# Four residual graph layers: the last bias as a TensorE product, its parts split on ScalarE and VectorE, later weight waits and a new sequence of calls

### What does this kernel compute?

```python
def L0(X, A):                        # two-hop attention transition
    Xw = X @ Wv + bv
    e = leaky_relu((Xw @ aw[:d, 0])[:, None, :] + (Xw @ aw[d:, 0])[:, :, None] + ab[0], 0.2)
    alpha = A * exp(e)
    T = alpha / (alpha.sum(-1, keepdims=True) + 1e-12)
    H = 0; Xk = X
    for k in range(3):
        H = H + Xk @ Wk[k] + bk[k]
        Xk = T @ Xk
    return relu(H)

def L1(X, A):                        # 8 heads of 32
    Xp = einsum('bnd,hdk->bhnk', X, Wp) + bp
    Xc = einsum('bhnk,hjk->bhnj', Xp, C)
    attn = tanh(A[:, None] * einsum('bhnj,bhmj->bhnm', Xc, Xp))
    return relu(heads_side_by_side(einsum('bhnm,bhmk->bhnk', attn, Xp)))

def L2(x, A):
    q, k, v = x @ W_qk.T (halves), x @ W_v.T
    w = softmax(sum(q @ k.T / 8 * A, -1, keepdims=True), axis=1)
    return w * v

def L3(x, A):
    x = relu(A @ (x @ W1) + b1)
    x = relu(A @ (x @ W2) + b2)
    return A @ (x @ W3) + b3

for L in (L0, L1, L2, L3):
    x = layernorm(x + L(x, adj))     # eps 1e-5
```

### What does the change do?

The last layer's bias is loaded as three rows beside those of the first block, split by ScalarE (`bias_hi`) and VectorE (`bias_lo`), and put into the output's half bank by one product of ones with it ahead of each `c_s3`; `c_out` then adds to it. The broadcast load and GpSimd's `c_x3b` and `split_bias` go. For the last lane `x3` itself is added by the product with the identity, as `yb` was. The warming products stand in three places, the waits for weights 3, 5 and 6 stand before their first users, GpSimd writes its constants ahead of the statistics' constant parts, and the sequences of calls of TensorE, ScalarE and VectorE are other ones over their whole length, of which the diff shows the parts around these edits.

```diff
--- before.py
+++ after.py
@@ -182,9 +182,8 @@
         aw_c, bv_c, bp_c, b1_c, b2_c, ab_c = (at.take(*shape) for shape in COLUMNS)
         z_bias = sb("z_bias", [P, 2])
         z_const = sb("z_const", [P, 1])
-        bias_raw = sb("bias_raw", [P, D])
-        bias_rows = sb("bias_rows", [P, D], F32R)
-        b3_rows = sb("b3_rows", [P, D])
+        bias_raw = sb("bias_raw", [P, 2 * D])
+        bias_rows = sb("bias_rows", [P, 2 * D], F32R)
         c_t = sb("c_t", [P, C, P])
         ident = sb("ident", [P, P])
         ones = sb("ones", [P, P])
...
 
                 sp.wait_ge(bias_zeroed, 1)
                 for p0 in (0, DH):
-                    sp.dma_start(bias_raw[p0:p0 + 3, :], bk[:, 0:D]).then_inc(bias_loaded, 16)
-
-            def load_b3():
-                sp.dma_start(b3_rows[:], bk[0:1, D:2 * D].broadcast_to([P, D])).then_inc(b3_loaded, 16)
+                    sp.dma_start(bias_raw[p0:p0 + 3, :], bk).then_inc(bias_loaded, 16)
 
             def load_c():
...
-            load_b3()
...
                     pe.wait_ge(h_ready[2], t.at(1))
 
-                high_rows(t.half(b, 1), t.h2_hi, b, W_S3, D, True)
+                pe.matmul(t.half(b, 0), ones_r[:], bias_rows[:, D:2 * D], start=True, stop=False,
+                          skip_group_check=True)
+                high_rows(t.half(b, 1), t.h2_hi, b, W_S3, D, False)
 
...
-            def c_x3b(t, b):
-
-                pe.wait_ge(x3b_ready, t.at(G, b + 1))
-                pe.matmul(t.half(b, 0), ident[:], t.yb[:, b, :], start=False, stop=False, skip_group_check=True)
+            def c_x3(t, b):
+
+                pe.wait_ge(x_ready[2], t.at(1))
+                pe.matmul(t.half(b, 0), ident[:], t.x3[:, b, :], start=False, stop=False, skip_group_check=True)
 
             def c_out(t, b):
 
                 pe.wait_ge(s_ready[3], t.at(G, b + 1))
-                pe.matmul(t.half(b, 0), t.adj[:, b, :], t.s[:, b, :], start=not t.last, stop=True,
+                pe.matmul(t.half(b, 0), t.adj[:, b, :], t.s[:, b, :], start=False, stop=True,
                           skip_group_check=True).then_inc(o_mm, 1)
 
...
-            def has_bias_rows():
-
-                pe.wait_ge(bias_ready, 1)
+            def has_bias_rows(n):
+
+                pe.wait_ge(bias_ready, n + 1)
...
             warm(WARM[0])
-            warm(WARM[1])
-            warm(WARM[2])
             has_weights(0, 0)
             a_xw1(l0, 0, [0])
             a_xw1(l0, 1, [0])
+            warm(WARM[1])
             has_weights(0)
             a_xw1(l0, 0, [1])
             a_xw1(l0, 1, [1])
             start()
             start_bias()
+            warm(WARM[2])
             has_weights(1)
             a_y2(l0, 0)
             a_y2(l0, 1)
             a_y2(l1, 0)
+            a_y2(l1, 1)
             has_consts()
+            a_si(l0)
             a_xw1(l1, 0)
+            a_si(l1)
+            has_bias_rows(0)
             has_weights(2)
-            a_si(l0)
-            a_y2(l1, 1)
-            has_bias_rows()
             a_xw0(l0, 0)
-            a_si(l1)
             a_xw0(l0, 1)
             a_rsum(l0)
             a_xw0(l1, 0)
+            a_rsum(l1)
             a_rt(l0)
             a_xw1(l1, 1)
-            a_rsum(l1)
...
-            b_qkv(l1, 1)
-            has_weights(6)
-            has_weights(5)
...
+            has_weights(5)
             c_h1(l0)
...
+            has_weights(6)
+            c_s2(l0)
+            c_s2_lo(l0)
+            c_ax(l1)
             c_h2(l0)
             c_ak(l3)
-            c_ax(l1)
...
+            c_s3_lo(l0, 0)
             has_weights(7)
+            has_bias_rows(1)
             c_s3(l0, 1)
-            c_h1(l1)
-            c_s3_lo(l0, 0)
+            c_h1_lo(l1)
             c_s3_lo(l0, 1)
-            c_h1_lo(l1)
...
-            c_x3b(l3, 0)
+            c_x3(l3, 0)
             c_s3_lo(l3, 0)
...
+            def bias_hi(n):
+
+                act.wait_ge(bias_loaded, 16 * 2)
+                half = slice(n * D, (n + 1) * D)
+                act.activation(bias_rows[:, half], bias_raw[:, half], copy).then_inc(bias_hi_ready, 1)
...
             split_weights(2)
+            bias_hi(0)
             a_y2(l0)
             a_y2(l1)
             a_exp(l0)
+            xa_hi(l2)
+            split_weights(3)
             a_exp(l1)
-            xa_hi(l2)
...
-            split_weights(4)
             a_tanh(l0, 1)
+            start()
+            split_weights(7)
             has_biases()
             a_tanh(l1, 1)
...
+            def bias_lo(n):
+
+                dve.wait_ge(bias_hi_ready, n + 1)
+                low, half = slice(DH, 2 * DH), slice(n * D, (n + 1) * D)
+                dve.tensor_tensor(bias_rows[low, half], bias_raw[low, half], bias_rows[low, half].bitcast(F32),
+                                  ALU.subtract).then_inc(bias_ready, 1)
...
             def c_sum(t, b):
 
-                dve.wait_ge(x3b_ready, t.at(G, b + 1))
+                dve.wait_ge(x_ready[2], t.at(1))
                 dve.wait_ge(o_mm, t.at(G, b + 1))
-                dve.tensor_tensor(t.yo[:, b, :], t.bank(b)[:, 0:D], t.yb[:, b, :], ALU.add).then_inc(y_ready[3], 1)
+                dve.tensor_tensor(t.yo[:, b, :], t.bank(b)[:, 0:D], t.x3[:, b, :], ALU.add).then_inc(y_ready[3], 1)
...
             lo_of_weights(0, 0)
+            lo_of_weights(0, 1)
             xa_lo(l0, [1])
-            lo_of_weights(0, 1)
             lo_of_weights(1, 0)
             start()
             lo_of_weights(1, 1)
+            start_bias()
+            z_constant()
             lo_of_weights(1, 2)
             xa_lo(l1)
+            bias_lo(0)
             lo_of_weights(2)
-            start_bias()
-            z_constant()
             a_z(l0)
+            a_z(l1)
             a_alpha(l0)
-            a_z(l1)
+            a_alpha(l1)
...
-            def split_bias():
-
-                pool.wait_ge(bias_loaded, 16 * 2)
-                pool.tensor_copy(bias_rows[:], bias_raw[:]).then_inc(bias_hi_ready, 1)
-
-                pool.wait_ge(bias_hi_ready, 1)
-                low = slice(DH, 2 * DH)
-                pool.tensor_tensor(bias_rows[low, :], bias_raw[low, :], bias_rows[low, :].bitcast(F32),
-                                   ALU.subtract).then_inc(bias_ready, 1)
-
...
-            def c_x3b(t, b):
-
-                pool.wait_ge(b3_loaded, 16)
-
-                pool.wait_ge(x_ready[2], t.at(1))
-                pool.tensor_tensor(t.yb[:, b, :], t.x3[:, b, :], b3_rows[:], ALU.add).then_inc(x3b_ready, 1)
...
+            start()
             eps_parts()
-            start()
-            split_bias()
             norm_scale(0, l0)
```

More of the change, by code:

```diff
@@ L282, in build @@
         s_ready = [None, None, sem("s2_ready"), sem("s3_ready")]
-        x3b_ready = sem("x3b_ready")
         o_mm = sem("o_mm")
@@ L741, in _ @@
             a_xw0(l1, 0)
+            a_rsum(l1)
             a_rt(l0)
             a_xw1(l1, 1)
-            a_rsum(l1)
             a_ty2(l0)
+            a_y2(l2, 0)
             a_rt(l1)
-            a_y2(l2, 0)
+            a_y2(l2, 1)
             a_tz(l0)
-            a_y2(l2, 1)
+            a_ty2(l1)
             a_xw0(l1, 1)
-            has_c()
-            a_ty2(l1)
             a_si(l2)
+            a_tz(l1)
             a_y2(l3, 0)
-            a_tz(l1)
             a_y2(l3, 1)
@@ L758, in _ @@
             a_rsum(l2)
-            a_si(l3)
             a_xw1(l2, 0)
+            has_weights(3)
             a_xpt(l0)
             a_xpt_lo(l0)
+            a_rt(l2)
+            a_xw1(l2, 1)
+            a_si(l3)
+            has_c()
+            a_xct(l0)
             a_x1t(l1)
-            has_weights(3)
-            a_xw1(l2, 1)
-            a_rt(l2)
+            a_xp(l0)
+            a_xw0(l2, 0)
             a_xpt(l1)
             a_xpt_lo(l1)
-            a_xp(l0)
-            a_xct(l0)
-            a_xw0(l2, 0)
             a_ty2(l2)
+            a_rsum(l3)
             a_xp(l1)
-            a_rsum(l3)
             a_xct(l1)
-            a_rt(l3)
             a_xw0(l2, 1)
@@ L779, in _ @@
             a_scores(l0, l1, 0)
+            a_rt(l3)
             a_xw1(l3, 0)
             a_xw1(l3, 1)
+            a_ty2(l3)
             a_xw0(l3, 0)
-            a_ty2(l3)
             a_scores(l0, l1, 1)
@@ L793, in _ @@
             a_xh(l0)
-            a_xpt_lo(l2)
             a_x1t(l3)
             a_xh(l1)
-            a_xp(l2)
+            a_xpt_lo(l2)
             a_xpt(l3)
@@ L800, in _ @@
             a_xct(l2)
-            b_x2t(l0)
+            a_xp(l2)
             a_xp(l3)
             a_xct(l3)
+            b_x2t(l0)
+            a_scores(l2, l3, 0)
             has_weights(4)
             b_qkv(l0, 0)
-            a_scores(l2, l3, 0)
             b_qkv_lo(l0, 0)
@@ L809, in _ @@
             b_qkv_lo(l0, 1)
+            a_scores(l2, l3, 1)
             b_x2t(l1)
             c_ak(l0)
-            a_scores(l2, l3, 1)
-            b_qkv(l1, 0)
             c_wt(l0)
-            b_qkv_lo(l1, 0)
-            b_qkv(l1, 1)
```

(219 more changed lines are left out.)

1 line of the change is left out of this document (removed).

### What does the profiler show before the change?

One profiled execution on the slowest core, in us unless ns is written; L12 is line 12 of the kernel. 1 busy time (PEld: TensorE's weight loads), 2 busy tenths in 40 slices (PEclk: granted clock), 3 DMA queues, 4 the chain that ended last, 5 costly groups with the idle time before them and its releaser, 6 DMA issues.

```text
span 116.0 us, 2479 instructions; the slowest of 8 cores (113.7 to 116.0 us)
## 1 busy us (share of the span) xinstructions
PE 107.6 (93%) x952; PEld 99.7 (86%) x952; DVE 81.4 (70%) x218; ACT 62.3 (54%) x142; POOL 23.2 (20%) x44
## 2 busy tenths in 40 slices
PE   5999699999999999999999988799999999999950
PEld 5999699989999989898888876689999899998720
DVE  0230905829987228698997897999899774768992
ACT  2431423527619540797682778267488819869210
POOL 6000400002020002002202000602223100299280
PEclk9999959999999999999999999999999999999999
DMA  1999996850000000000000000000000000011124
GB/s 51 198 265 329 296 198 73 211 203 6 0 8 0 0 0 6 0 0 8 0 0 0 6 0 0 0 0 6 3 0 0 0 6 0 0 45 45 45 90 136
DMA packets 5606, 6.48 MB, mean 56 GB/s; under 512 B 854, under 2 KB 4316, under 8 KB 5596
## 3 DMA queue, kind: packets, MB, share of 16 engines
q1 hardware_dynamic: 5164, 5.81, 18.3%
q10 hardware_dynamic: 432, 0.53, 2.1%
HBM read 5.29 MB, written 1.05 MB: 55 GB/s over the span
## 4 chain that ended last, share of the span: by engine, by line
PE 61%; DVE 16%; issue 12%; POOL 5%; ACT 4%; POOLq 0%; DVEq 0%
PE ps L683 7%; PE ps L375 6%; PE ps L377 5%; PE ps L376 5%; PE ps L566 4%; DVE space L1179 4%; DVE stats L1160 4%; PE ps L497 3%; PE ps L541 3%; PE ps L519 3%; PE ps L410 3%; DVE space L1293 2%; POOL space L1505 2%; PE ps L426 2%; PE ps L434 2%
## 5 line engine op out<-in xcount | busy, mean ns | idle before, releaser
L1474 POOL TENSOR_TENSOR rs<-mv,neg_half 128x2 f32<-128x2 f32 (+1 forms) x20 | 14.7, 733 | 80.1 <-DVE mv L1169 79.9
L375 PE MATMUL ps<-w_hi,split 128*128 128x256 f32 (+1 forms) x48 | 15.6, 324 | 0.9 <-ACT w_hi L919 0.9
L924 ACT ACTIVATE space<-ps 128x512 f32<-128x512 f32 x20 | 11.8, 598 | 7.3 <-PE ps L497 3.5
L1179 DVE TENSOR_SCALAR space<-space,mv,rs 128x256 f32<-128x256 f32 x30 | 12.8, 461 | 2.5 <-POOL rs L1474 2.4
L396 PE MATMUL ps<-w_lo,split 128*128 128x256 f32 (+1 forms) x48 | 14.5, 321 | 0.0
L377 PE MATMUL ps<-w_hi,split 128*128 128x256 f32 (+1 forms) x48 | 14.2, 295 | 0.0
L376 PE MATMUL ps<-w_lo,split 128*128 128x256 f32 (+1 forms) x48 | 14.1, 294 | 0.0
L397 PE MATMUL ps<-w_hi,split 128*128 128x256 f32 (+1 forms) x48 | 13.4, 299 | 0.0
L924 ACT ACTIVATE split<-ps 128x512 fp32r<-128x512 f32 x12 | 7.2, 600 | 8.5 <-PE ps L417 4.4
L1160 DVE BATCH_NORM_STATS2 stats<-space 128x6 f32<-128x256 f32 x30 | 11.5, 416 | 0.2
L977 ACT ACTIVATE space<-space 128x1024 f32<-128x1024 f32 x8 | 8.2, 1054 | 4.8 <-DVE space L1261 4.8
(11 more groups left out here) (98 smaller groups left out, 236.3 us busy)
## 6 DMA issues: line engine op xcount, KB each, us to landing
w_raw<-in_wraw SPq DMA_DIRECT2D x5, 256.0 KB, 9.6
space<-in_x SPq DMA_DIRECT2D x4, 256.0 KB, 5.7
out<-space SPq DMA_DIRECT2D x8, 128.0 KB, 1.7
space<-in_xT SPq DMA_DIRECT2D x3, 256.0 KB, 7.2
space<-in_aT SPq DMA_DIRECT2D x4, 128.0 KB, 6.7
w_raw<-in_wraw SPq DMA_DIRECT2D x1, 384.0 KB, 9.1
wv_cols<-in_wvT ACTq DMA_DIRECT2D x1, 262.5 KB, 6.5
w_raw<-in_wraw ACTq DMA_DIRECT2D x2, 128.0 KB, 4.2
```

The lines of the kernel that those rows point to most:

```text
L375: pe.matmul(dst, left[1], right[0], start=start, stop=False, skip_group_check=True)
L924: act.activation(dst, t.bank(bank), copy).then_inc(ready, 1)
L1179: op = dve.tensor_scalar(dst[:, b, :], y[:, b, 0:D], t.mv[n][:, b, 0:1], t.rs[n][:, b:b + 1], ALU.subtract, ALU.mult)
L1474: pool.tensor_tensor(t.rs[n][:, part], t.mv[n][:, part, 1], neg_half[:, part], ALU.pow)\
```

### What were the times without the change?

| | |
|---|---|
| time, median of 3 (lowest, highest) | 117.41 us (116.33, 118.24) |
| profiled execution: its time | 118.0 us |
| profiled execution: span of the slowest core | 116.0 us |
| spans of the eight cores | 114.0, 114.1, 113.9, 113.8, 113.9, 113.7, 115.0, 116.0 us |
| mean granted TensorE clock of the eight | 0.996, 0.990, 0.999, 1.000, 1.000, 0.993, 0.984, 0.985 |
| busy, slowest core: TensorE | 107.6 us (93%) |
| VectorE | 81.4 us (70%) |
| ScalarE | 62.3 us (54%) |
| GpSimd | 23.2 us (20%) |
| bytes moved by DMA | 6.48 MB, nearly all before 26 us |

### What happened to the run time?

Faster: a run takes 1.6% less time than it did.

| | before | after |
|---|---|---|
| time, median of 20 runs | 117.88 us (116.33 to 119.22) | 115.51 us (115.02 to 129.04) |
| ratio | | 0.984 (0.981 to 0.987) |
| span, slowest core of the profiled execution | 116.0 us | 113.7 us |
| spans of the eight cores | 113.7 to 116.0 us | 112.6 to 113.7 us |

What follows compares the result with a forecast made beforehand. TensorE was taken to bound the kernel, nearly throughout after the first phase. The terms -0.3 - 0.8 - 1.2 + 0.95 - 0.3 - 0.3 = -1.95 us took 117.4 to 115.4 us, range 113.4 to 117.8 us.

Steps and rivals of the forecast that it cites:

- Constants first: At the start: the statistics tile's two fills move behind GpSimd's constants, so the warming pieces begin about 0.3 us earlier.
- The gap filled: Ahead of the first row products with the second weight: the last warming part fills TensorE's 0.81 us gap, gaining about 0.8 us.
- side work: Bias splits on ScalarE and VectorE: about 0.4 us each, said to have room there.
- The fall gone: After the gap, clock 0.79 from 12 to 16 us: without the fall 1.6 us return, three chances in four, counted 1.2 us.
- Eight bias products: In the saturated last phase: eight added products of 256 columns, 0.12 us each, cost 0.95 us together.
- GpSimd's additions gone: In the tail: eight additions, 5.8 us mostly beside the path, go; an inverse root queued behind them may come 0.3 us sooner.
- new sequence: In the middle: the new order may close some small gaps of TensorE or open others; a guessed gain of 0.3 us.

### Why was the prediction right in its time, and where its steps missed?

The change was predicted to take the kernel from 117.4 to 115.4 us, and it took it from 117.88 to 115.51 us, ratio 0.984 (0.981 to 0.987). **The main cause is twofold: TensorE no longer stands idle at about 12 us, where a gap of 0.87 us was followed by a fall of its clock on the slowest core, and a second wait of TensorE, of up to 1.0 us at 26 us, which would have kept most of this gain, is gone too.** With the warming products put back in front, and all else of the change kept, the clock fell on seven of eight cores of the profiled execution and the kernel took 117.62 us, ratio 1.004: the whole gain was gone. With only two edits to the kernel before, the warming products in three places and ScalarE's split of the sixth weights (weights 6) two calls later, it took 115.47 us, ratio 0.985: the whole gain was there. The first of them alone gave 116.81 us, the second alone 117.32 us.

Step by step:

- *Constants first: 0.3 us sooner.* The first warming product started at 1.20 us where it had started at 1.35 us. Right in kind, half the size; and the kernel with the two edits alone, which still started at 1.35 us, took 115.47 us, so no part of it is seen in the time.
- *The gap filled: 0.8 us.* On the slowest core the gap was 0.87 us and went; the first product with the second weight came at 12.07 us, not 12.98 us. On the six cores without a fall the gap had only been 0.36 us. This step failed for them: the prediction read one core and took its gap for everybody's. What made it long there was GpSimd: its subtraction for the bias rows held VectorE's last four columns of the second weight, 680 ns where they take 158 ns alone. With that split moved to ScalarE and VectorE and all warming still in front, the gap was 0.4 us on every core of the profiled execution and no clock fell there. The prediction had counted these splits as side work.
- *The fall gone: 1.2 us, as three chances in four of 1.6 us.* It went on all eight cores of the profiled execution. From the first product with the second weight to the end, cores of the kernel before took 103.0 us with a fall against 101.7 us without, so its price was 1.3 us; where only the sixth weights' split was moved, it was 102.9 us against 101.4 to 101.8 us. The price had been read as 1.6 us, too high; weighed with the chance, the term of 1.2 us came out near by that weighing and not by its reading.
- *Eight bias products: 0.95 us more.* This term was too large. Without them the kernel took 114.89 us, so they cost about 0.6 us. The count of 0.12 us each took the whole of it to reach the end. TensorE shows no idle where they stand, so what took up the other third is open.
- *GpSimd's additions gone: 0.3 us, new sequence: 0.3 us.* The step failed in what it left out. The sequence held the second cause: ScalarE's split of the sixth weights waited 1.28 us for its load, with an evacuation behind it that TensorE needed, 1.01 us. This was on four cores of the kernel before, those with the earliest first product, and so it bound as soon as the late cores caught up: with the warming products alone moved, six cores had it and the kernel took 116.81 us, where 116.2 us had been expected. The profile's page and the trace of the slowest core can't show it, since that core came late enough to find the weights there; the trace of an earlier core does.

What the rest of the change is worth can be bounded. Since the two edits alone reach 115.47 us and the whole change 115.51 us, the bias through TensorE, GpSimd's relief and all the other new order come to nothing within the runs' spread. With 0.6 us paid for the bias products, the rest gives about as much back. One part that the trace shows is VectorE's last operation of the norms, which GpSimd's additions had slowed; this group of the kernel before and after, slowest core (busy us, mean ns):

```profile
L1179 DVE TENSOR_SCALAR space<-space,mv,rs 128x256 f32<-128x256 f32 x30 | 12.8, 461 | 2.5 <-POOL rs L1474 2.4
```

```profile
L1190 DVE TENSOR_SCALAR space<-space,mv,rs 128x256 f32<-128x256 f32 x30 | 11.1, 405 | 1.4 <-POOL rs L1487 1.4
```

It took 1.7 us less in all. Four of them took about twice their time, each beside one of GpSimd's additions, as here in the kernel before; the pair at 80.16 us has no addition beside it:

```profile
74.81 0.72 POOL L1505 TENSOR_TENSOR space<-space,b_rows 128x256 f32<-128x256 f32 x1
74.88 1.13 DVE L1179 TENSOR_SCALAR space<-space,mv,rs 128x256 f32<-128x256 f32 x2
...
80.16 0.73 DVE L1179 TENSOR_SCALAR space<-space,mv,rs 128x256 f32<-128x256 f32 x2
```

How much of that reaches the end was not tried by itself.

So the time came out near for two reasons: the terms for the gap and the fall were read from the core that set the time, and came near for it; and, by luck, an overpriced bias stood against a gain of the sequence that was only guessed. With these terms for the gap and the fall, a prediction for the warming products alone would have missed: they gave 1.0 us between the medians, not 2.0 us.

### What carries over to other kernels?

Where the metric is the slowest core, read the others too: a gain on the slowest is worth only the distance to the next thing that binds the rest, and here that was a wait for a load that the late core never had. A wait for data needed much later, placed in an in-order engine ahead of an evacuation, is free until the work before it gets faster. Work meant to keep TensorE busy belongs in the places where it would stand idle, not all in front: the same 22 products (10, 6 and 6) took 117.62 us in front and 115.51 us in three places. Not every idle stretch is such a place: behind waits of 0.7 to 1.6 us elsewhere the clock stayed up.

### What did the runs show of the hardware?

- A gap of well under 1 us can be followed by a fall of the granted clock from 2.4 GHz to 1.2 GHz. In the profiled executions gaps at about 12 us, right behind twelve products of two columns, of 0.36 to 0.52 us were followed by no fall, one of 0.6 us by a fall, gaps of 0.7 us by a fall on seven cores of eight, and gaps of 0.85 and 0.87 us by a fall on both.
- The length alone does not settle it. One core with 0.7 us there kept its clock, every core of the kernel before kept it behind 0.72 us near 72 us, and waits of up to 1.6 us at 26 us, behind products of 258 columns, were followed by none. What makes the difference was not tried.
- One fall cost 1.3 us of the end, and the lower level showed for 3.4 us on the slowest core.
- GpSimd reading SBUF held a VectorE operation with two inputs in SBUF for 0.52 us, four columns wide. Which cores were hit depended on when the load of the bias rows landed: GpSimd's work on them began between 9.97 and 12.17 us.
- A VectorE operation with one large input was slowed too: two of them took 1.13 us beside an addition of GpSimd's and 0.73 us without one.
